# Three attention layers of a twelve-layer decoder: from loops over pairs of sequences to one flow with four heads a step

## The chip, the cores and the metric

The kernel runs on one core of a Trainium2 chip. The metric is the device time of one execution in microseconds (us), taken as the median of several. Inside the core five engines run side by side and are tied together by semaphores: TensorE (PE, with its weight loads PEld) for matrix products, VectorE (DVE), ScalarE (ACT), GpSimd (POOL), and SyncE (SP), which issues transfers here. TensorE writes to PSUM alone, a memory of eight banks of 512 float32 columns on 128 partitions. VectorE and ScalarE read PSUM; GpSimd does not touch it here.

## The reference

The input `x` is 8 sequences of 256 tokens by 256 features. It passes through twelve residual layers, each `x = x + layer(layernorm(x), ...)`. Three of them are concerned here, and they are numbered as in the kernel:

```
layer 0: 16 heads of width 16, 4 key/value groups, masked: key j seen by query i when i-128 < j <= i
layer 1:  8 heads of width 32, keys and values from a context of 256 tokens by 192 features
layer 6: 16 heads of width 16, not masked

q = h @ Wq + bq;  k = kv @ Wk + bk;  v = kv @ Wv + bv        (split into heads)
scores = q k^T / sqrt(width)                                 (per head 256 x 256)
out = softmax(scores) v;   x = x + out @ Wo + bo
```

The other nine (a time-mixing layer, a normalised attention, an attention over selected tokens, four attentions with heads of width 64 and two expert layers) are computed as before. Everything is float32, apart from the masks, which are bfloat16.

## The kernel before, in words

All activations stay on chip in `X`. The layers run one after another, and each ends in a barrier of all engines. Each engine's instructions are written out by hand in one list, and the order in the list is the order in which the engine takes them; only semaphores (`wait_ge`) hold it back.

Layers 0, 1 and 6 are computed by `attention`. It loops over four pairs of sequences, with a barrier at the end of each (L695 in the rows). One pass of the loop is:

1. The projections of q, k and v of both sequences (L846, L849, L856), each brought out of PSUM by ScalarE or VectorE. Nothing else can run yet.
2. A pipeline of steps, two heads each: 16 steps for 16 heads, 8 steps for 8. In step s TensorE computes the scores of two heads (L883, in layer 0 on top of a mask product at L876) into banks 0 and 1 or banks 2 and 3 in turn, then transposes the probabilities of step s-1 (L900), then multiplies the transposed probabilities of step s-2 by the values (L940). VectorE takes the maxima over the keys, one instruction a head (L1067). ScalarE takes the exponentials, two a head, each of which also sums its row (L794). The transposed probabilities come back through one VectorE copy (L1074) and one ScalarE copy (L803).
3. A tail: the last steps without new scores, then the transposes for the next pair (L619) and the output projection (L909), which VectorE adds to `X` (L1094).

Sums are inverted by VectorE (L1080), spread over columns by GpSimd (L736), transposed by TensorE (L948), and multiplied onto the head outputs (L1104), which ScalarE has first copied out of PSUM (L811, tile `ob`). The layer norm of the next pair is spread over the steps of the present one.

A head of width 16 or 32 takes 32 of the 128 rows of TensorE when scores are computed, and 32 of the 128 columns when values are multiplied. `place` gives the heads of a step different row groups. Each float32 product stands as two MATMUL instructions in the profile.

Four other attention layers (4, 7, 9, 10) are computed by `flow`, which has no loop over pairs: the steps run through all eight sequences, and the projections of the next sequence ("items") are put between the steps.

## Time and profile before

| | |
|---|---|
| median of 3 runs | 3706.22 us (3701.68 to 3711.76) |
| the profiled execution | 3712.42 us |
| its span in the trace | 3710.4 us |
| PE busy | 3218.6 us (87%) |
| PE weight loads busy | 2082.5 us (56%) |
| VectorE busy | 1863.0 us (50%) |
| ScalarE busy | 1417.8 us (38%) |
| GpSimd busy | 215.5 us (6%) |
| granted TensorE clock, mean | 0.902 of full speed |

"Busy" is the share of the span in which an engine has an instruction under way. Matrix products overlap, so that the time from the start of one to the start of the next is shorter than the duration given for one. A row of a timeline gives start, duration, engine, line, operation, the tile written and the tile read, shapes and how many instructions were merged, and in brackets how long the engine had been idle and what released it.

### The profile page before, as it was taken

Reading aid. Unit: us, or ns where it says so; the run is one execution under the profiler, and the core shown is the slowest. Engines: PE = TensorE matmul, PEld = TensorE weight load, DVE = VectorE, ACT = ScalarE, POOL = GpSimd, SP = SyncE. Lnnn points to the kernel's source line nnn. Section 1 sums busy time; section 2 is a strip of 40 time slices with the busy share of each in tenths; the row PEclk is TensorE's granted clock in tenths of the full one; section 3 lists DMA queues with packets and bytes.
Section 4 is the critical chain, followed back from the end, with each engine's and each line's share of the span. In section 5 each row is a group of like instructions: output and inputs, shape, how many; then the busy total and the mean of one; then the engine's idle time right before and its main releaser. Section 6 shows DMA issues by size and latency. Waiting matters only on the chain. (4 is left out here: it accounts for less than half of the span.)

```text
span 3710.4 us, 48639 instructions
## 1 busy us (share of the span) xinstructions
PE 3218.6 (87%) x17264; PEld 2082.5 (56%) x17292; DVE 1863.0 (50%) x4547; ACT 1417.8 (38%) x4738; POOL 215.5 (6%) x282
## 2 busy tenths in 40 slices
PE   7998876888899997879999999988999999962994
PEld 4555544444666664445556666664566666651662
DVE  5565575453555664436564556525555555652002
ACT  4554432332344542326564445400244444520110
POOL 1000001000000000000000000000000000013003
PEclk9999986886999996559999999998999999975997
DMA  1000001000000000010000000040000000041112
GB/s 49 0 0 17 9 17 47 0 0 0 22 3 5 3 1 15 0 47 1 0 0 32 3 5 3 7 198 0 25 1 1 1 2 14 5 181 48 57 57 79
DMA packets 22296, 88.56 MB, mean 24 GB/s; under 512 B 2479, under 2 KB 15502, under 8 KB 18689
## 3 DMA queue, kind: packets, MB, share of 16 engines
q1 hardware_dynamic: 19072, 79.04, 5.6%
q0 software_dynamic: 3072, 7.50, 0.7%
q8 instruction: 95, 1.56, 0.2%
q14 instruction: 57, 0.46, 0.0%
HBM read 72.74 MB, written 14.68 MB: 24 GB/s over the span
## 5 line engine op out<-in xcount | busy, mean ns | idle before, releaser
L794 ACT ACTIVATE Pb<-ps,nm 128x256 f32<-128x256 f32 (+1 forms) x768 | 326.3, 437 | 265.0 <-DVE nm L1067 183.0
L1361 ACT ACTIVATE Pb<-ps,nm 128x256 f32<-128x256 f32 (+1 forms) x896 | 397.2, 462 | 5.9 <-DVE nm L1447 4.7
L1067 DVE TENSOR_REDUCE nm<-ps 128x2 f32<-128x512 f32 (+1 forms) x448 | 236.3, 571 | 125.1 <-PE ps L883 123.5
L1353 ACT ACTIVATE PT<-ps 128x512 f32<-128x512 f32 (+1 forms) x224 | 126.9, 567 | 444.0 <-PE ps L1406 444.0
L1447 DVE TENSOR_REDUCE nm<-ps 128x2 f32<-128x512 f32 x320 | 205.9, 685 | 116.1 <-PE ps L1393 116.0
L1421 PE MATMUL ps<-PT,work 128*64 128x256 f32 (+1 forms) x1792 | 229.2, 376 | 37.2 <-DVE PT L1453 33.1
L900 PE MATMUL ps<-ident,Pb 128*128 128x128 f32 x1280 | 217.2, 299 | 37.1 <-ACT Pb L794 18.8
L1393 PE MATMUL ps<-work 64*128 64x256 f32 (+1 forms) x1792 | 240.6, 387 | 3.5 <-ACT Pb L1361 3.5
L1406 PE MATMUL ps<-ident,Pb 128*128 128x128 f32 x1664 | 230.7, 280 | 10.5 <-DVE Pb L1469 9.7
L1249 PE MATMUL ps<-hT,arena 128*128 128x256 f32 x896 | 220.2, 392 | 0.3 <-ACT hT L1291 0.2
L1406 PEld LDWEIGHTS ps<-ident,Pb 128*128 128x128 f32 x1664 | 178.0, 141 | 73.8 <-issue 33.5
L1393 PEld LDWEIGHTS ps<-work 64*128 64x128 f32 x1792 | 154.3, 186 | 106.7 <-issue 86.4
L883 PE MATMUL ps<-work 32*128 32x256 f32 (+1 forms) x1536 | 210.1, 394 | 0.0
L900 PEld LDWEIGHTS ps<-ident,Pb 128*128 128x128 f32 x1280 | 143.3, 147 | 118.1 <-ACT Pb L794 61.7
L1266 PE MATMUL ps<-arena,work 128*128 128x256 f32 x896 | 203.5, 380 | 2.3 <-ACT work L1369 2.3
L1469 DVE TENSOR_TENSOR Pb<-Pb,rs 128x1024 f32<-128x1024 f32 x160 | 196.0, 1225 | 5.5
L1421 PEld LDWEIGHTS ps<-PT,work 128*64 128x64 f32 x1792 | 112.2, 136 | 149.7 <-issue 119.7
L940 PE MATMUL ps<-PT,work 128*32 128x256 f32 (+1 forms) x1536 | 195.8, 376 | 0.0
L1361 ACT ACTIVATION_READ_ACCUMULATOR Pb<-ps,nm 128x1 f32 x896 | 190.4, 213 | 0.0
L1249 PEld LDWEIGHTS ps<-hT,arena 128*128 128x128 f32 x896 | 166.4, 194 | 35.7 <-issue 14.2
L1266 PEld LDWEIGHTS ps<-arena,work 128*128 128x128 f32 x896 | 166.9, 190 | 27.2 <-issue 6.0
L883 PEld LDWEIGHTS ps<-work 32*128 32x128 f32 x1536 | 126.8, 201 | 80.3 <-issue 40.5
(293 smaller groups left out, 4984.2 us busy)
## 6 DMA issues: line engine op xcount, KB each, us to landing
work<-moe SPq DMA_DIRECT2D x10, 2048.0 KB, 27.2
arena<-moe SPq DMA_DIRECT2D x6, 2048.0 KB, 13.7
arena<-w SPq DMA_DIRECT2D x2, 4224.0 KB, 12.9
cT<-ctxT SPq DMA_DIRECT2D x24, 192.0 KB, 2.9
arena<-w SPq DMA_DIRECT2D x1, 4096.0 KB, 12.1
xb<-work SPq DMA_DIRECT2D x2, 2048.0 KB, 9.1
Pb<-xb SPq DMA_DIRECT2D x8, 512.0 KB, 4.8
arena<-w SPq DMA_DIRECT2D x2, 1282.0 KB, 5.5
```

The costliest lines, as they stand in the source:

```text
L794: nc.scalar.activation(k.Pb[:, s % 2, m, 0:keys], k.ps[:, 2 * (s % 2) + j, q * S:q * S + keys], ACT.Exp, bias=k.nm[:, s, m:m + 1], accum_o ...
L883: i = nc.tensor.matmul(k.ps[:, 2 * (s % 2) + j, q * S:q * S + keys], k.QT[rows, qc, a * L.TB + q * P:a * L.TB + (q + 1) * P], KT[rows, c, ...
L900: i = nc.tensor.transpose(k.ps[:, 4 + j, o:o + P], k.Pb[:, u % 2, 2 * j + qt, kt * P:(kt + 1) * P], k.ident[:])
L1067: nc.vector.tensor_reduce(k.nm[:, s, 2 * j:2 * j + L.nt], src, AX.X, ALU.max, negate=True).then_inc(k.negmax_ready, 1)
L1249: i = nc.tensor.matmul(out[:, x * S:(x + 1) * S], wq[:, m, (c + x) * P:(c + x + 1) * P], k.hT[:, m, a * S:(a + 1) * S], start=m == 0, stop ...
L1266: i = nc.tensor.matmul(out[:, 0:D], OT[u % 4][:, m, c * P:(c + 1) * P], wo[:, m, :], start=m == 0, stop=m == L.NC - 1)
L1361: nc.scalar.activation(probs(g, j, qt), k.ps[:, j, lo:hi], ACT.Exp, bias=k.nm[:, g % 16, m:m + 1], accum_out=k.sums[:, g % 16, m:m + 1]).t ...
L1393: m = nc.tensor.matmul(k.ps[:, j, lo:hi], QT[a][rows, i, qt * P:(qt + 1) * P], KT[a][rows, i, 0:hi - lo], start=not masked, stop=True, ski ...
L1406: m = nc.tensor.transpose(k.ps[:, 4 + j, n * P:(n + 1) * P], probs(s, j, qt)[:, kt * P:(kt + 1) * P], k.ident[:])
L1421: m = nc.tensor.matmul(k.ps[j * L.dh:(j + 1) * L.dh, 6, q0:S], V[u % 2][:, kt, (2 * i + j) * L.dh:(2 * i + j + 1) * L.dh], k.PT[:, s % 2, ...
L1447: m = nc.vector.tensor_reduce(k.nm[:, g % 16, 2 * j:2 * j + 2], src.rearrange("p (q n) -> p q n", q=2), AX.X, ALU.max, negate=True)
L1469: m = nc.vector.tensor_tensor(x, x, r.unsqueeze(2).to_broadcast([P, 4, S]), ALU.mult)
```

## The change

A new function `fours` computes layers 0, 1 and 6. It is one flow through all eight sequences with one barrier before it and one after. A step has four heads. Their scores go to banks 0 to 3, which are written again in the next step (before, two sets of two banks took turns). One VectorE instruction takes the maxima of two heads, reading two neighbouring banks. The four heads share one accumulation of head outputs in bank 6; bank 7 takes the items one at a time.

With 16 heads a sequence has four steps (32 in the layer), with 8 heads two (16 in the layer). The items of sequence u+1 and the output projection ("o") of sequence u-1 are placed as follows; "first" is behind the transposes of the step before, "second" at the end of the step.

| | first place | second place |
|---|---|---|
| 16 heads, step 0 | k | |
| 16 heads, step 1 | q | |
| 16 heads, step 2 | v | |
| 16 heads, step 3 | | o, hT |
| 8 heads, step 0 | k | q |
| 8 heads, step 1 | v | o, hT |

"hT" are the transposes of the normalised input. Each item waits until the one before it has left bank 7. The masks are built in the work area at the start, and only their packed form `triangle` of 384 columns is kept, one for each kind of mask; layer 0's mask product is 4 times 384 columns a step of four heads instead of 2 times 512 a step of two. Two more copies and a wait stand on GpSimd at the start. Weights are packed in plain head order for these layers.

The core of the diff (in the order ScalarE, TensorE, VectorE, behind the placing of the items):

```
+    def pieces(self, u, i):
+        if u % 2 == 0:
+            return [x for x in range(5, 7) if (x - 5) * (self.NSU // 2) // 2 == i]
+        return [x for x in range(5) if x * self.NSU // 5 == i]
...
+    def tensor_item(pe, n):
+        kind, u, engine = F_.items[n]
+        out = k.ps[:, F_.bank(n), :]
+        if n > F_.first:
+            engine = F_.items[n - 1][2]
+            pe.wait_ge(k.copied_v if engine == "v" else k.copied_a, F_.copied(n, engine))
...
+            for g in range(GT + 1):
+                if g:
+                    act.wait_ge(k.pT_ready, 4 * g - 1)
+                    nc.scalar.activation(PT[:, 2, 0:used], k.ps[:, 4, 0:used], ACT.Copy).then_inc(k.pT_copied_a, 1)
+                ended = F_.ended(g)
...
+                    for r in range(4):
+                        if r == 3 and ended:
+                            values(act, ended)
+                        act.wait_ge(k.negmax_ready, 2 * g + r // 2 + 1)
+                        if g:
+                            act.wait_ge(k.pT_ready, 4 * (g - 1) + r + 1)
+                        for qt in range(2):
+                            m = 2 * r + qt
+                            lo, hi = columns(qt)
+                            nc.scalar.activation(Pb[:, r, lo:hi], k.ps[:, r, lo:hi], ACT.Exp,
+                                                 bias=nm[:, g % 8, m:m + 1],
+                                                 accum_out=sums[:, g % 8, m:m + 1]).then_inc(k.probs_ready, 1)
+                    act.wait_ge(k.pT_ready, 4 * g + 2)
+                    nc.scalar.activation(PT[:, 1, 0:used], k.ps[:, 5, 0:used], ACT.Copy).then_inc(k.pT_copied_a, 1)
+                for half in range(2):
+                    for n in F_.slot(g, half):
+                        scalar_item(act, n)
...
+                    if g:
+                        pe.wait_ge(k.probs_ready, 8 * g)
...
+                    for qt in (1, 0):
+                        lo, hi = columns(qt)
+                        for r in range(4):
+                            rows = slice(32 * r, 32 * (r + 1))
+                            m = nc.tensor.matmul(k.ps[:, r, lo:hi], QT[a][rows, i, qt * P:(qt + 1) * P],
+                                                 KT[a][rows, i // parts, 0:hi - lo], start=not masked, stop=True,
+                                                 skip_group_check=masked)
...
+            def negmax(g, r):
+                dve.wait_ge(k.scores_ready, 4 * g + r + 2)
+                src = k.ps[:, r:r + 2, :]
+                to = nm[:, g % 8, 2 * r:2 * r + 4].rearrange("p (r q) -> p r q", q=2)
...
+                    m = nc.vector.tensor_reduce(to, src.rearrange("p r (q n) -> p r q n", q=2), AX.X, ALU.max,
+                                                negate=True)
...
+            for n in F_.at[-1]:
+                vector_item(dve, n)
+            for piece in range(5):
+                norm_part(dve, 1, piece)
...
+FOURS = (0, 1, 6)
+            elif n in FOURS:
+                fours(k, n)
```

How the change moves instructions is seen in layer 1. First TensorE before, in the middle of the loop over pairs: scores (L883), transposes (L900), values (L940) and the transposes of the inverted sums (L948), two heads a step.

```order
L883 MATMUL ps<-work 128x256 [waits probs_ready]
L883 MATMUL ps<-work 128x256 x3
L900 MATMUL ps<-ident,Pb 128x128 [waits pT_copied_v,probs_ready]
L900 MATMUL ps<-ident,Pb 128x128 x3
L900 MATMUL ps<-ident,Pb 128x128 [waits pT_copied_a,probs_ready]
L900 MATMUL ps<-ident,Pb 128x128 x3
L940 MATMUL ps<-PT,work 32x256 [waits pT_copied_v]
L940 MATMUL ps<-PT,work 32x256
L940 MATMUL ps<-PT,work 32x256 [waits pT_copied_a]
L940 MATMUL ps<-PT,work 32x256
L948 MATMUL ps<-ident,rexp 128x128 [waits rexp_ready]
L948 MATMUL ps<-ident,rexp 128x128
```

Then TensorE now, from the item k of a sequence's first step to the scores of its second step. L1616 is the item k and, further down, the item q; L1833 are the values, L1840 the inverted sums, L1786 the transposes and L1808 the scores.

```order
L1616 MATMUL ps<-cT,arena 128x256 [waits ctx_odd,copied_a]
L1616 MATMUL ps<-cT,arena 128x256 x3
L1833 MATMUL ps<-PT,work 32x256 [waits pT_copied_a,pT_copied_v,av_normed]
L1833 MATMUL ps<-PT,work 32x256 x7
L1840 MATMUL ps<-ident,rexp 128x128 [waits rexp_ready]
L1840 MATMUL ps<-ident,rexp 128x128
L1786 MATMUL ps<-ident,Pb 128x128 [waits pT_copied_v,probs_ready]
L1786 MATMUL ps<-ident,Pb 128x128 x3
L1616 MATMUL ps<-hT,arena 128x256 [waits copied_a,copied_v]
L1616 MATMUL ps<-hT,arena 128x256 x3
L1808 MATMUL ps<-work 128x256 [waits probs_ready]
L1808 MATMUL ps<-work 128x256 x7
```

Scores and values now come eight products at a time. The item q, which waits for a ScalarE copy (`copied_a`), stands in front of the next step's scores.

ScalarE before, inside a pair of layer 1: four exponentials (L794), a copy of transposed probabilities (L803), the copy of the head outputs (L811), and the exponentials of the next step.

```order
L794 ACTIVATE Pb,sums<-ps,nm 128x256 [waits negmax_ready]
L794 ACTIVATE Pb,sums<-ps,nm 128x256
L803 ACTIVATE PT<-ps 128x512 [waits av_ready,pT_ready]
L811 ACTIVATE ob<-ps 128x256 [waits av_ready]
L794 ACTIVATE Pb,sums<-ps,nm 128x256 [waits negmax_ready,pT_ready]
L794 ACTIVATE Pb,sums<-ps,nm 128x256
```

ScalarE now, in layer 1 from the third head's exponentials (L1766) to the first of the next step: L1745 copies the head outputs, L1770 and L1752 copy transposed probabilities, L1642 copies the item k and L1647 the item q.

```order
L1766 ACTIVATE Pb,sums<-ps,nm 128x256 [waits pT_ready,negmax_ready]
L1766 ACTIVATE Pb,sums<-ps,nm 128x256
L1745 ACTIVATE ob<-ps 128x256 [waits av_normed,av_ready]
L1766 ACTIVATE Pb,sums<-ps,nm 128x256 [waits pT_ready,negmax_ready]
L1766 ACTIVATE Pb,sums<-ps,nm 128x256
L1770 ACTIVATE PT<-ps 128x512 [waits pT_ready]
L1642 ACTIVATE work<-ps,arena 128x256 [waits prod_ready]
L1642 ACTIVATE work<-ps,arena 128x256
L1647 ACTIVATE work<-ps,bqm,hm 128x256 [waits prod_ready]
L1647 ACTIVATE work<-ps,bqm,hm 128x256
L1752 ACTIVATE PT<-ps 128x512 [waits pT_ready]
```

The copy of the head outputs now stands between the exponentials of the third and the fourth head of one step, and the copies of the items stand behind all eight exponentials.

## Rows read from the trace of the kernel before

**Rows 1.** Layers 0, 1, 6: length, busy of five engines, clock, DMA share, GB/s.
```profile
0.00:290.20 290.20, 255.03 (x1772) 149.56 (x1800) 168.91 (x401) 154.62 (x614) 24.52 (x62) 0.98 0.04 16
290.20:487.90 197.70, 172.06 (x1024) 106.20 (x1024) 105.50 (x259) 93.83 (x320) 18.52 (x36) 0.94 0.04 12
1650.60:1953.10 302.50, 279.17 (x1800) 172.75 (x1800) 172.68 (x377) 173.84 (x613) 18.29 (x36) 0.95 0.04 15
```

**Rows 2.** Timeline of TensorE between two pairs of layer 0.
```profile
77.02 0.85 PE L940 MATMUL ps<-PT,work 128*32 128x256 f32 x8
...
82.31 1.89 PE L909 MATMUL ps<-arena,work 128*128 128x256 f32 x8
86.37 5.40 PE L846 MATMUL ps<-hT,arena 128*128 128x512 f32 x8 [2.16 <-PEq L210]
...
97.29 0.92 PE L883 MATMUL ps<-work 32*128 32x128 f32 x8
```

**Rows 3.** Timeline of TensorE, one step of two heads in layer 6.
```profile
1701.53 1.13 PE L883 MATMUL ps<-work 32*128 32x256 f32 x8
1702.60 1.09 PE L900 MATMUL ps<-ident,Pb 128*128 128x128 f32 x8
1703.62 1.06 PE L940 MATMUL ps<-PT,work 128*32 128x256 f32 x8
1704.61 0.48 PE L883 MATMUL ps<-work 32*128 32x256 f32 x2
```

**Rows 4.** Timeline, first scores of layer 1: two steps' heads at once.
```profile
306.30 1.16 PE L883 MATMUL ps<-work 32*128 32x256 f32 x16
307.47 0.69 DVE L1067 TENSOR_REDUCE nm<-ps 128x2 f32<-128x512 f32 x1 [0.63 <-PE ps L883]
```

**Rows 5.** Timeline of VectorE and ScalarE, one step in layer 1.
```profile
330.58 1.29 DVE L1067 TENSOR_REDUCE nm<-ps 128x2 f32<-128x512 f32 x2 [1.08 <-PE ps L883]
331.37 0.47 ACT L794 ACTIVATE Pb<-ps,nm 128x256 f32<-128x256 f32 x1 [0.66 <-DVE nm L1067]
...
332.28 0.47 ACT L794 ACTIVATE Pb<-ps,nm 128x256 f32<-128x256 f32 x1
332.64 0.21 ACT L794 ACTIVATION_READ_ACCUMULATOR Pb<-ps,nm 128x1 f32 x1
332.73 0.48 ACT L794 ACTIVATE Pb<-ps,nm 128x256 f32<-128x256 f32 x1
```

**Rows 6.** The page's costliest groups: a VectorE operation over 1024 elements.
```profile
L1469 DVE TENSOR_TENSOR Pb<-Pb,rs 128x1024 f32<-128x1024 f32 x160 | 196.0, 1225 | 5.5
```

**Rows 7.** Groups by form in layer 6: what one instruction takes.
```profile
L1067 DVE TENSOR_REDUCE nm<-ps 128x2 f32<-128x512 f32 x124 | 79.5, 685 | 42.3 <-PE ps L883 41.8
L1074 DVE COPY PT<-ps 128x512 f32<-128x512 f32 x64 | 43.7, 682 | 4.4 <-PE ps L900 4.1
L803 ACT ACTIVATE PT<-ps 128x512 f32<-128x512 f32 x64 | 38.9, 608 | 3.2 <-PE ps L900 3.2
...
L811 ACT ACTIVATE ob<-ps 128x256 f32<-128x256 f32 x16 | 6.4, 399 | 5.1 <-PE ps L940 5.1
```

**Rows 8.** Timeline, starts of layer 0, of layer 6's scores, and of layer 10.
```profile
12.32 1.94 PE L619 MATMUL ps<-ident,h 128*128 128x128 f32 x8 [12.32 <-PEq L282]
...
1671.12 2.00 PE L883 MATMUL ps<-work 32*128 32x256 f32 x16
...
3060.57 1.94 PE L1243 MATMUL ps<-ident,h 128*128 128x128 f32 x8 [3.06 <-PEq L210]
...
3074.88 1.13 PE L1393 MATMUL ps<-work 64*128 64x256 f32 x8
```

**Rows 9.** Layers 3, 5, 10: length, TensorE busy, clock, DMA share, GB/s.
```profile
725.80:770.20 44.40, 38.06 (x225) 0.87 0.00 0
1436.00:1487.00 51.00, 38.41 (x175) 0.60 0.00 1
3077.60:3306.30 228.70, 205.71 (x1186) 0.98 0.05 18
```

More of the change, by code:

```diff
@@ L49, in __init__ @@
         self.parts = 2 if dh == 16 else 1
-        self.order = [2 * g + j for j in range(2) for g in range(4)] if dh == 16 else list(range(self.per))
+        fours = dh == 16 and not normed and not selected
+        self.order = [2 * g + j for j in range(2) for g in range(4)] if dh == 16 and not fours else list(range(self.per))
         self.rows = max(dh, 32)
@@ L273, in _ @@
                                     channel_multiplier=-1).then_inc(k.consts, 1)
-            nc.gpsimd.tensor_copy(k.triangle[:, 0:S], k.mask["causal"][:, 1, :])
-            nc.gpsimd.tensor_copy(k.triangle[:, S:S + P], k.mask["causal"][:, 0, 0:P])
+            pool.wait_ge(k.consts, 20)
+            for m in ("causal", "window"):
+                nc.gpsimd.tensor_copy(k.triangle[m][:, 0:S], k.mask[m][:, 1, :])
+                nc.gpsimd.tensor_copy(k.triangle[m][:, S:S + P], k.mask[m][:, 0, 0:P])
     k.clear()
@@ L1386, in _ @@
                         for j in range(2):
-                            nc.tensor.matmul(k.ps[:, j, 0:used], k.identb[:], k.triangle[:],
+                            nc.tensor.matmul(k.ps[:, j, 0:used], k.identb[:], k.triangle[L.mask][:],
                                              start=True, stop=False, skip_group_check=True)
@@ L1477, in _, with __init__, ended, slot @@
                 vector_item(dve, n)
+    k.clear()
+class Fours:
+    def __init__(self, L):
+        self.NSU = L.H // 4
+        self.parts = L.parts
+        self.GT = B * self.NSU
+        self.items = []
+        self.at = {}
+        for u in range(-1, B):
+            plan = {}
+            if u < 0:
+                plan[-1] = [("hT", 0), ("hT", 1), ("k", 0), ("q", 0), ("v", 0)]
+            else:
+                for kind, v, slot in (("k", u + 1, 0), ("q", u + 1, 1 if self.NSU == 2 else 2),
+                                      ("v", u + 1, 2 if self.NSU == 2 else 4), ("o", u - 1, 2 * self.NSU - 1),
+                                      ("hT", u + 2, 2 * self.NSU - 1)):
+                    if 0 <= v < B:
+                        plan.setdefault(2 * u * self.NSU + slot, []).append((kind, v))
+            for slot in sorted(plan):
+                for kind, v in plan[slot]:
+                    self.at.setdefault(slot, []).append(len(self.items))
+                    self.items.append((kind, v, {"hT": "a", "k": "a", "q": "a", "v": "v", "o": "v"}[kind]))
+        self.first = len(self.at[-1])
+        self.last = len(self.items)
+        self.items.append(("o", B - 1, "v"))
+    def ended(self, g):
+        return g // self.parts if g % self.parts == 0 else 0
+    def slot(self, g, half):
+        return self.at.get(2 * g + half, []) if g < self.GT else []
+    def bank(self, n):
+        return n if n < self.first else 7
+    def copied(self, n, engine):
+        return sum(1 for s in self.items[0:n] if s[2] == engine)
+    def ends(self, kinds, u):
+        return max(n for n, s in enumerate(self.items) if s[0] in kinds and s[1] == u) + 1
+    def pieces(self, u, i):
+        if u % 2 == 0:
+            return [x for x in range(5, 7) if (x - 5) * (self.NSU // 2) // 2 == i]
+        return [x for x in range(5) if x * self.NSU // 5 == i]
```

291 lines of the change are left out of this document (289 added, 2 removed).

## The prediction

> **What bounds the kernel now.** I read the busy time of the three layers first, then TensorE's timeline inside and between pairs, then VectorE and ScalarE in one step. The three layers take 290.2 us (with the start of the program), 197.7 and 302.5, and TensorE is busy for 255.0, 172.1 and 279.2 of them; no other engine passes 174 [rows 1]. Inside a pair TensorE sets the pace: scores start at 1701.53, transposes at 1702.60, values at 1703.62 and the next scores at 1704.61, so a step of two heads is 3.08 us, and 6.16 for four heads [rows 3]. Between pairs nothing overlaps: in layer 0 the last values start at 77.02 and the first scores of the next pair at 97.29 (with their mask product just ahead): 20.3 us, of which 3 are a step's own work, and this four times a layer [rows 2]. There are 64, 32 and 64 steps. By steps alone the layers would be some 195, 99 and 197 us; the rest is start, gaps and tails. So the question is what a four-head step costs once the gaps are gone.
>
> **The chain through one step of four heads, layer 6.** Scores, maxima and exponentials can't overlap with the next step's, since banks 0 to 3 are used again.
> - Scores: sixteen products over four row groups took 1.16 us, where eight over two took 1.13, and the reduction began 0.01 after them [rows 3, 4]. I take 1.17. The other bound is twice the eight, 2.2.
> - Maxima of two heads in one instruction: not in this trace. One head's 512 elements take 685 ns, two in a row 1.29 us; another VectorE operation over 1024 takes 1225 ns [rows 5 to 7]. Bounds: 0.69 (the second bank free) and 1.37 (twice one). I take 1.22, nearest in length. The third and fourth head's lies beside exponentials.
> - Exponentials: each starts 0.45 after the one before, the last ends with its read-out after 0.57 [rows 5]. Eight: 3.72. The first starts 0.1 after its maxima; TensorE restarts 0.1 after the last (estimate, by the same latency).
> - Sum: 0.1 + 1.17 + 1.22 + 0.1 + 3.72 = 6.31 us, against 6.16 before. Taken alone, the step gains nothing.
>
> Beside it must fit: scores 1.07, transposes 1.03, one item of eight products 1.8 (L909: 1.89 to its end [rows 2]), values 1.0, transposes 1.03: 5.9 us. A first-place item is therefore hidden. Two things are not.
> - The copy of head outputs stands between the third and fourth head's exponentials. With an item ahead, values end at about 4.9 us and the inverted sums at 5.3; ScalarE would reach the copy at 5.2, waits to 5.5, copies 0.4 [rows 7] and has 1.0 left: the step is 7.0, every second step.
> - "o" and "hT" in step 3 stand on TensorE ahead of the next scores. Transposes end at 5.4, o at 7.1; bank 7 must be emptied by VectorE (0.69, as one 512-element operation [rows 7]) before hT (0.9), so the next scores start at 9.2.
>
> A sequence is 7.0 + 6.3 + 7.1 + 9.2 = 29.6 us, eight are 237. The first sequence has no o and the last no items: -6.7. Pieces of the layer norm on VectorE that run past the point where maxima could start: +3 (estimate, 0 to 8). Steps of layer 6: 233.5 us.
>
> Layer 0 has 128 and 256 keys instead of 256 twice. Its mask product adds 0.75 ahead of scores, the maxima are shorter (1.0), the exponentials are 3.3, and item v is short: 7.2 + 6.2 + 6.6 + 8.95 = 28.95, in all 231.5 - 6.5 + 3 = 228 us.
>
> Layer 1 has five items on two steps. In the first step item q waits until ScalarE has copied item k, and that copy stands behind all exponentials: those end at 6.8, the copy of transposed probabilities 0.6 and k's two copies 0.9 make 8.3, q takes 1.8: 10.1 us. In the second, o waits for VectorE's copy of v (7.7), ends at 9.5, hT follows the addition: 11.5 us. Two steps 21.6, eight sequences 173, less 10.6 for the ends: 162 us.
>
> **Ends of the layers.** A flow's start is 14.3 us in layer 10 from the first transposes to the first scores [rows 8]. Mine have fewer items but a short block and all of a layer norm ahead of the first maxima: 15 after 12.3 in layer 0; 17.3 from layer 0's end in layer 1; in layer 6, where the scores started 20.5 after the layer before, 22 [rows 1, 8]. A tail is 7.9 from last values to the last addition (77.02 to 82.31, 1.89, 0.69) [rows 2, 7].
>
> | us | before | after |
> |---|---|---|
> | layer 0 | 290.2 | 12.3 + 15 + 228 + 7.9 = 263.2 |
> | layer 1 | 197.7 | 17.3 + 162 + 7.9 = 187.2 |
> | layer 6 | 302.5 | 22 + 233.5 + 7.9 = 263.4 |
>
> That is 27.0 + 10.5 + 39.1 = 76.6 us less. Against it I set 6.6 us for the clock: it was 0.98, 0.94 and 0.95 in the three layers [rows 1], and TensorE now waits in every step. Memory sets (half as long), GpSimd's extra copies (behind VectorE's first layer norm) and the transfers of the context, now halves but issued a sequence ahead, I cost at nothing; uncovered they would be 1 to 3 us in all. So -70: 3712.4 becomes 3642 for a profiled execution. That execution stood 6.2 above the median of 3706.2, so I forecast 3636.
>
> The rows show that with two sets of banks a step is 3.08 us and TensorE has hardly any pause, and that the new step's chain is 6.31 with one set. The Trainium skill (Perfetto Trace Analysis, Optimizing Tensor Performance, Matmuls) says that independent groups should rotate through different banks so that the evacuation of one overlaps the products of the next, which speaks against this change. By that rule alone each step would be 0.15 us longer than the two it replaces, 12 us over 80 steps; by the rows the gaps between pairs are worth more.
>
> **Rivals.**
> 1. *TensorE falls to 1.2 GHz and stays there.* For: layer 5, with short products and pauses, ran a 51 us stretch at a mean of 0.60, and layer 3, where TensorE alternates with exponentials, 44 us at 0.87; against: layer 10 ran 229 us at 0.98 with TensorE busy for 206 [rows 9]. In layers 0 and 6 I expect it busy for 80 to 85%, in layer 1 for some 75%, where it would fall first. There, at half speed, the two steps become 16.5 and 18 us (scores 2.1, transposes 1.75 each, items 3.5, values 2, each behind the waits above): 34.5 - 21.6 = 12.9 us over eight sequences, +103. Time: 3636 + 103 = 3739, slower than before. It decides from about 70 us lost, which is two thirds of layer 1, or some 14 steps of layers 0 and 6 at +5 us. The skill (TensorE: Matmul & The Clock Gate, The HAM clock gate) says that the throttled state is the default and activity releases it; which level each layer gets no row can say.
> 2. *The pace stays with TensorE and nothing waits.* If o, hT and the item waits cost no more than their products, 64 steps fall from about 7.3 to 6.4 and layer 1 loses another 25: -80, time 3555. For it: flows such as layer 10 keep TensorE busy for 90% [rows 9]. Against it: bank 7 holds one item, and each copy stands late on its engine.
> 3. *The four streams don't run side by side in a step.* Scores on the path +1.0, values +1.0 in part: +80 to +120 over 80 steps, time about 3730. Rows 4 speak against it for scores; for values over four column groups I have no full row.
> 4. *Waits that I missed take a further 0.9 us a step.* 80 steps: the gain is gone, 3706. Against: the step has one chain, and it is priced by rows.
>
> **How the numbers follow.** Forecast 0.70 (3600 to 3665 as its own range, by 0.3 us either way for 80 steps and the bounds of the starts); rival 1 0.11; rival 2 0.08; rival 3 0.04; rival 4 0.07. A difference of 0.3% (11 us) is about what a measurement of this kernel tells from none. Faster: 0.70 + 0.08 + small falls of the clock (0.02 of rival 1) + 0.03 of rival 4 = 0.83; the same 0.05; slower 0.12. The range leaves out most of rival 2 and of rivals 1 and 3: 3590 to 3695.
>
> **What would show it.** Right: in layers 0 and 6 about 7.2 and 7.4 us from one step's first scores to the next's, every fourth step near 9 with o and hT ahead of the scores; in layer 1 steps of 10 and 11.5 in turn, with TensorE idle before item q until a ScalarE copy; a two-bank maximum of 1.2 us; scores of four heads in about 1.2; the three layers near 263, 187 and 263 us. Wrong: a granted clock under 0.9 in any of the three; eight score products ending 2 us after they start; steps of layer 6 over 8 us or at 6.3 throughout; layer 1 slower than before.

## The result and the profile after

| | before | after |
|---|---|---|
| median (runs) | 3706.43 us (3701.68 to 3711.76, 4) | 3581.47 us (3578.06 to 3583.06, 4) |
| ratio, 95% interval | | 0.967 (0.9641 to 0.9698) |
| the profiled execution, its span | 3712.42, 3710.4 us | 3581.41, 3579.7 us |
| granted TensorE clock, mean | 0.902 | 0.907 |

The change takes off 125 us. The forecast was 3636, in a range from 3590 to 3695: the sign was right, the size 54.5 us short, and the time lies below the range.

Windows of the profile after over layers 0, 1 and 6, with the columns of [rows 1]:

```profile
0.00:249.52 249.52, 194.42 (x1856) 140.10 (x1856) 141.16 (x388) 165.99 (x649) 25.57 (x65) 0.99 0.05 19
249.52:429.90 180.38, 140.69 (x1088) 102.78 (x1088) 94.72 (x212) 102.12 (x344) 17.77 (x36) 0.95 0.05 14
1571.40:1820.92 249.52, 206.44 (x1856) 148.89 (x1856) 156.12 (x300) 184.56 (x648) 18.75 (x37) 0.96 0.05 19
```

Against [rows 1] the layers lose 40.7, 17.3 and 53.0 us: 111.0 together, where 76.6 were forecast. TensorE's clock did not fall (0.99, 0.95, 0.96 for 0.98, 0.94, 0.95), although TensorE is now busy for only 78 to 83% of a layer. ScalarE's share rose to 74% in layer 6 (57% before).

One four-head step of layer 6 in the timeline after (the first of a sequence; the loads of weights and most read-outs are left out). It answers to [rows 3, 5]:

```profile
1646.18 1.15 PE L1808 MATMUL ps<-work 32*128 32x256 f32 x16
...
1647.38 1.22 DVE L1865 TENSOR_REDUCE nm<-ps 128x4 f32<-128x1024 f32 x1 [1.85 <-PE ps L1808]
...
1648.64 0.47 ACT L1766 ACTIVATE Pb<-ps,nm 128x256 f32<-128x256 f32 x1
...
1650.00 1.07 PE L1833 MATMUL ps<-PT,work 128*32 128x256 f32 x16
...
1651.01 0.44 PE L1840 MATMUL ps<-ident,rexp 128*128 128x128 f32 x2
...
1651.48 0.38 ACT L1745 ACTIVATE ob<-ps 128x256 f32<-128x256 f32 x1
...
1652.83 0.71 PE L1808 MATMUL ps<-work 32*128 32x256 f32 x8 [0.51 <-ACT Pb L1766]
```

The maxima and the copy of head outputs as groups of layer 6, against [rows 7]:

```profile
L1865 DVE TENSOR_REDUCE nm<-ps 128x4 f32<-128x1024 f32 x64 | 77.7, 1216 | 26.3 <-PE ps L1808 26.3
...
L1745 ACT ACTIVATE ob<-ps 128x256 f32<-128x256 f32 x16 | 6.1, 384 | 3.7 <-PE ps L1840 3.7
```

Read the timeline by starts: scores at 0, maxima at 1.20, exponentials at 2.46, the copy of head outputs at 5.30, the next scores at 6.65. Sixteen products over four row groups run in 1.15 us (1.17 in the forecast), the two-bank maximum is 1.22, as forecast. The next scores wait for ScalarE's last exponential, as said.

The last 20 us lie where nothing was changed. Windows over layer 3, before (first block) and after; then two of its four passes after (a pass is a loop over one pair, from first scores to first scores); then a stretch at half clock, which starts 9 us ahead of the second of these passes and runs into it, and the part of that stretch in which TensorE is never idle:

```profile
580.20:941.10 360.90, 288.26 (x1384) 161.56 (x1384) 165.14 (x452) 104.29 (x209) 34.68 (x44) 0.74 0.03 12
```

```profile
522.00:863.00 341.00, 267.40 (x1384) 152.61 (x1384) 165.46 (x452) 104.19 (x209) 34.68 (x44) 0.79 0.03 13
560.90:639.10 78.20, 61.74 (x346) 35.75 (x346) 39.54 (x106) 25.83 (x52) 8.03 (x10) 0.85 0.00 1
715.90:813.40 97.50, 82.12 (x344) 44.39 (x344) 39.54 (x106) 25.93 (x52) 8.04 (x10) 0.66 0.00 0
706.90:761.50 54.60, 49.24 (x198) 25.60 (x200) 13.62 (x31) 14.78 (x27) 1.98 (x5) 0.50 0.00 0
717.10:761.40 44.30, 44.30 (x180) 21.22 (x178) 7.30 (x17) 12.92 (x24) 0.00 (x0) 0.50 0.00 0
```

The same instructions take 78 or 97.5 us, by whether the granted clock stays at 1.2 GHz for 54.6 us on end. It stays there although TensorE is busy without a pause for the last 44 us of them. Before, two of layer 3's passes were long; after, one.

### The profile page after: what moved, and what is told of

The parts are those of the page before. It is cut to its first block and busy times, and to the rows that moved or that the text cites. A ratio compares the mean times of both kernels' runs of the same rounds, so it can differ in the third digit from the quotient of the medians.

```text
span 3579.7 us, 48514 instructions
## 1 busy us (share of the span) xinstructions
PE 3031.0 (85%) x17468; PEld 2034.9 (57%) x17468; DVE 1807.9 (51%) x4409; ACT 1448.1 (40%) x4832; POOL 216.5 (6%) x286
## 3 DMA queue, kind: packets, MB, share of 16 engines
q8 instruction: 125, 2.05, 0.2%
## 5 line engine op out<-in xcount | busy, mean ns | idle before, releaser
L1365 ACT ACTIVATE Pb<-ps,nm 128x256 f32<-128x256 f32 (+1 forms) x896 | 397.3, 463 | 5.9 <-DVE nm L1451 4.7
L1766 ACT ACTIVATE Pb<-ps,nm 128x256 f32<-128x256 f32 (+1 forms) x640 | 281.0, 464 | 26.1 <-DVE nm L1865 15.0
L1410 PE MATMUL ps<-ident,Pb 128*128 128x128 f32 x1664 | 230.7, 280 | 10.7 <-DVE Pb L1473 9.9
L1410 PEld LDWEIGHTS ps<-ident,Pb 128*128 128x128 f32 x1664 | 178.0, 141 | 74.0 <-issue 33.5
L1786 PE MATMUL ps<-ident,Pb 128*128 128x128 f32 x1152 | 163.3, 283 | 10.0 <-ACT Pb L1766 10.0
L1265 PE MATMUL ps<-arena,cT 96*128 96x512 f32 x320 | 154.0, 607 | 0.0
L1260 PE MATMUL ps<-cT,arena 96*128 96x256 f32 x640 | 152.5, 383 | 0.0
L1786 PEld LDWEIGHTS ps<-ident,Pb 128*128 128x128 f32 x1152 | 128.2, 144 | 42.7 <-issue 27.3
L1295 ACT ACTIVATE work<-ps 128x512 f32<-128x512 f32 x154 | 93.2, 606 | 139.8 <-PE ps L1265 85.1
L1865 DVE TENSOR_REDUCE nm<-ps 128x4 f32<-128x1024 f32 x96 | 116.7, 1217 | 62.1 <-PE ps L1808 62.1
## 6 DMA issues: line engine op xcount, KB each, us to landing
work<-moe SPq DMA_DIRECT2D x10, 2048.0 KB, 27.5
```

The lines of the kernel that those rows point to most:

```text
L1260: i = nc.tensor.matmul(out[:, x * S:(x + 1) * S], wk[:, m, (c + x) * P:(c + x + 1) * P], kv_in[0:kr, m, a * S:(a + 1) * S], start=m == 0, ...
L1265: i = nc.tensor.matmul(out, kv_in[0:kr, m, a * S + t * P:a * S + (t + 1) * P], wv[:, m, c0:c0 + BANK], start=m == 0, stop=m == KD - 1)
L1365: nc.scalar.activation(probs(g, j, qt), k.ps[:, j, lo:hi], ACT.Exp, bias=k.nm[:, g % 16, m:m + 1], accum_out=k.sums[:, g % 16, m:m + 1]).t ...
L1410: m = nc.tensor.transpose(k.ps[:, 4 + j, n * P:(n + 1) * P], probs(s, j, qt)[:, kt * P:(kt + 1) * P], k.ident[:])
L1766: nc.scalar.activation(Pb[:, r, lo:hi], k.ps[:, r, lo:hi], ACT.Exp, bias=nm[:, g % 8, m:m + 1], accum_out=sums[:, g % 8, m:m + 1]).then_in ...
L1786: m = nc.tensor.transpose(k.ps[:, 4 + r % 2, n * P:(n + 1) * P], Pb[:, r, lo + kt * P:lo + (kt + 1) * P], k.ident[:])
```

## The experiments

The same chip ran the kernel before beside each group. A layer's length below is read from one issue of weights to the next; for the kernel after it gives 249.1, 180.4 and 249.4.

| kernel | median us (runs) | ratio to before, 95% | layer 0 | layer 1 | layer 3 | layer 6 |
|---|---|---|---|---|---|---|
| before | 3706.4 (4) | | 289.9 | 197.7 | 360.9 | 302.5 |
| after | 3581.5 (4) | 0.967, 0.9641 to 0.9698 | 249.1 | 180.4 | 341.1 | 249.4 |
| only0 | 3664.4 (4) | 0.9885, 0.9835 to 0.9936 | 248.1 | 200.3 | 360.7 | 294.7 |
| only1 | 3698.2 (10) | 0.9961, 0.9922 to 0.9999 | 290.4 | 183.4 | 366.1 | 300.9 |
| only6 | 3659.5 (4) | 0.9873, 0.9822 to 0.9923 | 290.8 | 198.3 | 360.7 | 248.0 |
| pause5 | 3699.1 (10) | 0.9989, 0.996 to 1.0018 | 287.8 | 198.3 | 340.7 | 299.0 |
| bunched | 3762.6 (4) | 1.0138, 1.0107 to 1.0169 | 325.4 | 206.8 | 340.5 | 334.3 |
| single_pair | 3584.1 (4) | 0.9656, 0.9642 to 0.967 | 251.8 | 180.5 | 341.2 | 249.4 |
| single_own | 3571.9 (4) | 0.9633, 0.9617 to 0.9649 | 242.6 | 180.4 | 341.2 | 246.0 |
| k_on_v | 3605.5 (5) | 0.9726, 0.9692 to 0.976 | 248.8 | 179.1 | 341.7 | 248.1 |
| norm_late | 3585.5 (4) | 0.966, 0.9629 to 0.9692 | 247.2 | 176.5 | 361.2 | 245.5 |
| early | 3534.1 (4) | 0.9522, 0.9509 to 0.9535 | 239.8 | 154.0 | 341.1 | 235.7 |
| early_ob | 3548.5 (4) | 0.956, 0.9546 to 0.9573 | 231.9 | 155.2 | 361.2 | 232.6 |
| best | 3539.8 (4) | 0.9543, 0.9528 to 0.9559 | 231.5 | 152.1 | 361.4 | 228.6 |
| best_p1 | 3518.2 (5) | 0.9485, 0.9469 to 0.95 | 232.7 | 151.3 | 363.2 | 228.8 |
| best_own | 3514.2 (6) | 0.949, 0.9456 to 0.9525 | 225.2 | 151.6 | 341.2 | 222.2 |
| best_own_p3 | 3510.6 (7) | 0.9469, 0.9444 to 0.9494 | 226.2 | 152.1 | 360.6 | 222.2 |

The layers are those of the one profiled execution, the medians of all executions, and the executions of some kernels lie in two groups (more on this below). Of k_on_v the profiled one took 3582.5 us and the other four 3602.0 to 3608.4. So compare the layers rather than the medians.

### One layer at a time

In only0, only1 and only6 the flow is used for one of the three layers:

```diff
-FOURS = (0, 1, 6)
+FOURS = (0,)          # (1,) and (6,) in the other two
```

Only1 and only6 also keep the two masks in tiles of their own.

> The four-head flow in layer 0 alone; the other two attention layers go two heads a step as before. Theory (each layer's gain is its own, read from its steps): layer 0's stretch is 249.5 us as in the changed kernel, 40.7 less than before; layer 1 and the late one keep 197.7 and 302.5. The total is 3706 - 41 = 3665 us if layer 3, whose code is the same, keeps its two long passes, and 20 us less or more if the clock's fall lands otherwise there. Rival (the gains hang together, through the clock or the loads of weights): layer 0's stretch is off 249.5 by more than 5 us, or layers 1 and 6 change.

> The four-head flow in layer 1 alone. Theory of local gains: its stretch is 180.4 us, 17.3 less than before, the total 3706 - 17 = 3689 us, and 20 us less or more by layer 3's passes. Rival: it is nearer to the forecast 187, and the rest of what was seen came from the layers around it.

> The four-head flow in the late masked layer alone, with the masks in tiles of their own. Theory of local gains: its stretch is 249.5 us, 53.0 less than before, total 3706 - 53 = 3653 us; layer 3 lies ahead of it and is as before, two long passes, 360.9 us. Rival: layer 3 is shorter here too, so its 20 us come from something other than what ran ahead of it.

Against before, the layers of their own lose 41.8, 14.3 and 54.5 us (40.8, 17.3 and 53.1 in the kernel with all three). These gains add up, 110.6 for 111.2, which speaks for local gains. But a layer with the old code is not a fixed length either. Layer 6, which is not masked (the expectation of only6 has that wrong), is 302.5 us before, at a clock of 0.95, and 294.7 in only0, with the same code at a clock of 0.98:

```profile
1611.18:1905.89 294.71, 271.08 (x1800) 169.01 (x1800) 172.79 (x378) 173.84 (x613) 18.29 (x36) 0.98 0.04 15
```

That is the change in an untouched layer which only0's rival named, 7.8 us, and layer 1 was 2.6 longer there at a clock of 0.91. So the 53 us of layer 6 hold up to 8 that belong to the execution of before they are measured against. Only0 and only6 leave layer 3 at 360.7, so what each saves ahead of it or behind it does not shorten it by itself. In only1 its first pass was longer still, 366.1 in all.

### Layer 3 alone

pause5 is the kernel before, with five fills on VectorE between two barriers:

```diff
+            if n == 3:
+                pause(k, 5)      # five memsets of 2048 columns of k.W
             weights(k, n)
```

> The kernel before, with five fills of one work area on VectorE (about 9 us) put ahead of layer 3 and no other change. Theory (how many of layer 3's four passes are long is a matter of when the pass starts against the fall of the granted clock): layer 3's length moves by a multiple of about 20 us from 360.9, and the total is 3706 + 10 and -20, -40 or +20 with it. Rival (layer 3 gained for another reason, such as what the four-head layers leave behind in memory or on the queues): layer 3 stays at 360.9 +- 2 and the total is 3716.

Layer 3 of it:

```profile
591.60:932.30 340.70, 267.44 (x1384) 152.58 (x1384) 165.22 (x452) 104.20 (x209) 34.66 (x44) 0.79 0.03 13
```

A delay of 12 us (9 were expected) makes layer 3 20.2 us shorter, with no other change to the kernel. The clock goes from 0.74 to 0.79, as in the kernel after. So the 20 us need no four-head flow. Whether it is the moment of layer 3's start that decides, or TensorE's longer rest ahead of it, this run does not separate. Executions of one kernel seem to differ by it as well. Nineteen of before, run beside this group, lay at 3678.5 to 3680.8 (five) and 3707 to 3716 (fourteen); best_p1 took 3541.5 when profiled, with 363.2 us in layer 3, and 3517.8 to 3520.2 in four other executions. Before's two groups are 29 us apart, more than one pass's 20, and no trace of its lower group was taken: that part is argued, not shown. Layer 6's 7.8 us are one place where the rest may lie.

### What the gain is made of

bunched puts the items k, q and v at the end of a sequence too, with o and the transposes of h:

```diff
-for kind, v, slot in (("k", u + 1, 0), ("q", u + 1, 1 if self.NSU == 2 else 2),
-                      ("v", u + 1, 2 if self.NSU == 2 else 4), ("o", u - 1, 2 * self.NSU - 1),
+for kind, v, slot in (("k", u + 1, 2 * self.NSU - 1), ("q", u + 1, 2 * self.NSU - 1),
+                      ("v", u + 1, 2 * self.NSU - 1), ("o", u - 1, 2 * self.NSU - 1),
```

> The changed kernel with all five product items of a sequence (k, q, v, o, transposes of h) at the end of the sequence's last step, none beside the other steps. Theory (the gain of the change is that projections lie beside the exponentials of a step; a step itself is no faster than two of before): three products of 1.8 us and their copies, some 2.6 us each, come onto the chain once a sequence, the last step of layers 0 and 6 is about 16 us, the others stay at 6.2 to 7.1: +7.5 x 14 = +105, layer 1 +20, so 3706 us, no faster than before the change. Rival (a large part of the gain comes from something else, the loops and barriers gone): it stays 60 us or more faster than before, under 3650.

It is slower than the kernel before: the layers are 76, 26 and 85 us longer than after, 187 for the 125 expected. TensorE in the last step of a sequence, layer 6:

```profile
1752.95 1.89 PE L1616 MATMUL ps<-hT,arena 128*128 128x256 f32 x8
1755.77 1.99 PE L1616 MATMUL ps<-hT,arena 128*128 128x256 f32 x8 [0.93 <-ACT work L1642]
1759.79 2.56 PE L1621 MATMUL ps<-arena,hT 128*128 128x256 f32 x8 [2.02 <-ACT work L1647]
1763.33 3.78 PE L1627 MATMUL ps<-arena,work 128*128 128x256 f32 x8 [0.98 <-DVE work L1680]
1767.97 1.11 PE L1606 MATMUL ps<-ident,h 128*128 128x128 f32 x4 [0.85 <-DVE X L1662]
```

Five items in a row, from the second on each waiting for the copy of the one before it out of bank 7, and the step is 21.1 us where 16 were expected. The other steps stay at 6.2 to 7.7 once the first sequence is past. The granted clock over the layer, and over the middle of that step:

```profile
1673.20:2007.40 334.20, 234.25 (x1856) 162.74 (x1856) 157.34 (x300) 186.03 (x648) 18.73 (x37) 0.88 0.04 14
1756.90:1767.90 11.00, 7.21 (x21) 4.57 (x19) 1.56 (x5) 1.93 (x4) 0.00 (x0) 0.69 0.00 0
```

TensorE waits, the clock falls, and v takes 2.56 and o 3.78 us where each takes 1.89 at 2.4 GHz: 2.6 of the 5.1 us by which the step is longer than expected. Without the projections beside the exponentials nothing is left of the gain, so it lies in their place; the four-head steps bring none (6.27 us and more for 6.16). No run puts the items beside two-head steps, so what that would have given stays open.

### The two-bank maximum

single_pair does it as two one-bank instructions under the same wait and release; single_own gives each its own:

```diff
-                dve.wait_ge(k.scores_ready, 4 * g + r + 2)
-                src = k.ps[:, r:r + 2, :]
+                for x in range(r, r + 2):
+                    dve.wait_ge(k.scores_ready, 4 * g + x + 1)
+                    src = k.ps[:, x, :]
...
-                        act.wait_ge(k.negmax_ready, 2 * g + r // 2 + 1)
+                        act.wait_ge(k.negmax_ready, 4 * g + r + 1)
```

> The changed kernel with two one-bank maxima in place of each two-bank one, under the same single wait and the same single release. Theory (the two-bank instruction saves one fixed cost of a DVE instruction on the chain): each step is 0.10 to 0.15 us longer, 80 steps: +8 to +12 us, 3591. Rival (the maxima are covered by ScalarE's work of the last step): 0 +- 2.

> The changed kernel with one-bank maxima, each with a wait and a release of its own, so that the first head's exponentials need not wait for the second head's maxima. Theory (after a step's scores ScalarE waits for the maxima, and the step's chain begins with the first of them): the first exponentials start about 0.5 us earlier in each step, up to -0.5 x 80 = -40 us if nothing else holds ScalarE. Rival (ScalarE's copy of the last step's transposed probabilities, which stands ahead of the exponentials, comes later than the first maximum): 0 +- 3 us, and the two-bank instruction is worth nothing by itself.

single_pair: +2.6 us by the medians, +2.7 in layer 0 (0.13 in three steps of four), nothing in the lengths of layers 1 and 6 (a later sequence of layer 6 is 0.14 longer, 28.52 for 28.37). The direction of the theory, a quarter of its size. single_own is the better kernel: 9.6 us less by the medians, 6.5 and 3.4 of them in layers 0 and 6. Neither size that was expected of it came: not 40 and not 0. Step 2 of a sequence in layer 0, after and then single_own:

```profile
88.54 0.94 PE L1808 MATMUL ps<-work 32*128 32x256 f32 x16
...
89.54 1.02 DVE L1863 TENSOR_REDUCE nm<-ps 128x2 f32<-128x512 f32 x2 [1.13 <-PE ps L1808]
89.99 0.49 ACT L1752 ACTIVATE PT<-ps 128x384 f32<-128x384 f32 x1 [1.15 <-PE ps L1786]
...
90.59 0.37 ACT L1766 ACTIVATE Pb<-ps,nm 128x128 f32<-128x128 f32 x1
```

```profile
85.09 0.94 PE L1808 MATMUL ps<-work 32*128 32x256 f32 x16
...
86.04 1.15 DVE L1864 TENSOR_REDUCE nm<-ps 128x1 f32<-128x256 f32 x4 [1.09 <-PE ps L1808]
86.54 0.49 ACT L1752 ACTIVATE PT<-ps 128x384 f32<-128x384 f32 x1 [1.15 <-PE ps L1786]
...
86.93 0.36 ACT L1766 ACTIVATE Pb<-ps,nm 128x128 f32<-128x128 f32 x1
```

The first exponential starts 2.05 us after the scores, against 1.84. After, it starts as the maxima of both heads end, at 2.02. In single_own one head's maxima take half of the 1.15 us that the row of four has, so they are ready some 0.5 us earlier, but ScalarE is then still in the copy of the last step's probabilities, which starts at 1.45 in both. That step is 6.32 us in single_pair, 6.19 after and 5.97 in single_own: one instruction over two banks saves 0.13 and spends 0.35 on the wait, while the steps that an item delays show little of the second: 6.66 us in step 1 of all three kernels, 8.32, 8.19 and 8.15 in step 4.

### Where the rest of a step goes

early lets VectorE take an item of a step's first place ahead of the copy of probabilities, moves o to the first place of step 3, and has VectorE copy k in layer 1. k_on_v does the last alone, early_ob also moves the copy of head outputs behind all exponentials, norm_late moves five layer norm pieces behind step 0.

```diff
-"v", u + 1, ...), ("o", u - 1, 2 * self.NSU - 1),
+"v", u + 1, ...), ("o", u - 1, 3 if self.NSU == 2 else 6),
...
                     negmax(g, 2)
+                    for x in F_.slot(g, 0):
+                        vector_item(dve, x)
                     dve.wait_ge(k.pT_ready, 4 * g + 1)
```

> The changed kernel with its product items moved: VectorE takes an item of a step's first place right after the maxima of heads 2 and 3, with 16 heads the output projection stands in step 3's first place and the transposes of h in its second, and in layer 1 VectorE copies k instead of ScalarE. Theory (what a step still waits for beyond its seven dependent instructions is the copy of an item, done late on its engine): the step of 8.2 to 8.9 us with two items falls to about 7.0 in layers 0 and 6, -1.2 x 16 = -19 us in the two together, and layer 1's pair of steps from 20.65 to 19.6, -8; total 3581 - 27 = 3554, -+20 by the long passes of layer 3. Rival (the step's end is set by the chain through ScalarE's exponentials and copies, items lie beside it): layer stretches stay within 2 us of 249.1, 180.4, 249.4.

> The changed kernel, with item k of layer 1 copied by VectorE and not by ScalarE, nothing else moved. Theory (item q waited for k's copy, which stood behind all eight exponentials; with early items the whole pair of steps fell from 20.65 to 17.1, and this copy is the first step's part of it): the first step falls from 9.79 to about 7.8, layer 1 by 8 x 2 = 16 us to 164, the second step stays at 10.85. Rival (the copy on VectorE stands behind the product of the head outputs and is as late as before): 180 +- 2, and the gain of the early kernel came from the place of the items in VectorE's row.

> As the last, and ScalarE's copy of the two value products moved from between the third and the fourth head's exponentials to behind all eight. Theory: the copy is 0.35 us on the chain of ScalarE in every step that ends a chunk (32 in layers 0 and 6, 16 in layer 1), so a further -11 to -17 us. Rival: what it frees on ScalarE is lost on the way to VectorE's product and the next chunk, which stands behind it: 0, or slower by as much.

> The changed kernel with the five pieces of the second pair's layer norm moved from ahead of the first maxima to behind step 0's copies. Theory (in the start of a layer the first maxima wait for VectorE's layer norm, not for the scores: in the late layer the scores are issued at 13.7 us and the maxima begin at 18.2): the first maxima begin 1.7 us earlier in layer 0 and up to 4 us earlier in the late one, and each layer loses 1 to 4 us, -6 in all. Rival (the same pieces then hold up step 0 or 1 by as much): 0.

early: 47.4 us under the kernel after, where 27 were expected: 9.3 in layer 0 and 13.7 in layer 6 (19 expected), 26.4 in layer 1 (8 expected). Step 4 falls to 6.27 us in layer 0 and 6.37 in layer 6, from 8.19 and 8.4 to 8.9; layer 1's two steps from 9.79 and 10.85 to 7.80 and 9.31. k_on_v explains the size in layer 1. Timelines of its first step after, in k_on_v and in early (k's product, the row that copies k, q's product):

```profile
309.34 1.89 PE L1616 MATMUL ps<-cT,arena 96*128 96x256 f32 x8
...
314.29 0.85 ACT L1642 ACTIVATE work<-ps,arena 128x256 f32<-128x256 f32 x2
315.20 1.99 PE L1616 MATMUL ps<-hT,arena 128*128 128x256 f32 x8 [1.73 <-ACT work L1642]
```

```profile
308.96 1.89 PE L1616 MATMUL ps<-cT,arena 96*128 96x256 f32 x8
...
313.63 0.87 DVE L1667 TENSOR_SCALAR work<-ps,arena 128x256 f32<-128x256 f32 x2
...
314.56 1.99 PE L1616 MATMUL ps<-hT,arena 128*128 128x256 f32 x8 [1.46 <-DVE work L1667]
```

```profile
308.50 1.89 PE L1616 MATMUL ps<-cT,arena 96*128 96x256 f32 x8
...
310.63 0.86 DVE L1667 TENSOR_SCALAR work<-ps,arena 128x256 f32<-128x256 f32 x2
...
312.47 1.89 PE L1616 MATMUL ps<-hT,arena 128*128 128x256 f32 x8
```

k's product ends after 1.9 us in all three. Its copy begins 4.95 us after the product's start on ScalarE, 4.67 on VectorE at its old place, 2.13 at the new one. The step is 9.79, 9.53 and 7.80 us. The engine is worth 1.3 us in the layer where 16 were expected, the places of the items the other 25: the rival of k_on_v held. (k copied early on ScalarE was not run.) It is what stands ahead of a copy on its engine that prices an item, and both steps of layer 1 had it.

early_ob takes another 7.9 us off layer 0 and 3.1 off layer 6, with layer 1 1.2 longer: 9.8 in all, a little less than the 11 to 17 expected. Its median is above early's all the same, for layer 3 is 20 us longer (361.2) and layer 5, also unchanged, 2.7. norm_late takes off 1.9, 3.9 and 3.9 us, 9.7 for the 6 expected, and again meets the long layer 3 when profiled (3596.2 us; two other executions took 3573.3 and 3574.8).

best joins the three moves (the late copy of head outputs in layers 0 and 6 only), best_own adds single_own's maxima; best_p1 and best_own_p3 put one and three fills ahead of layer 3.

> The three moves together: items early, layer norm pieces behind step 0, and the copy of value products behind the exponentials in layers 0 and 6 only. Theory (they shorten different waits and add up): layer 0 239.8 - 8 - 2 = 230 us, layer 1 154.0 - 4 = 150, the late layer 235.7 - 3 - 4 = 229; total 3511 us, or 3531 if layer 3 has two long passes (361 us) instead of one (341). Rival (they share a wait): layer 0 stays above 235 and the total above 3520 with layer 3 at 341.

> The same with one fill on VectorE (about 3 us with its barriers) ahead of layer 3. Theory (a pass of layer 3 is 20 us longer or not by the moment at which it starts): layer 3 is 341 or 361 us and may differ from the kernel without the fill, all else equal within 1 us beside the 3 us. Rival (the length of layer 3 is a matter of what the layers ahead did): it is the same in both.

> Early items, late layer norm and late copy of the value products, with one-bank maxima of own waits and releases. Theory (now hardly a step waits for an item, so the 0.22 us that an own release gave in such steps comes in nearly all 64 steps of layers 0 and 6 and some of layer 1): -14 us against 3518 (one long pass in layer 3) or 3540 (two), so 3504 or 3526. Rival (the pace has passed to TensorE, whose products and transposes of a step take 5.9 us, or to ScalarE's eight exponentials and two copies): less than -5.

> The same with three fills (about 7 us with barriers) ahead of layer 3. Theory: layer 3 is 341 or 361 us by the moment of its start, so this differs from the kernel without fills by +7 alone or by +7 and 20 us either way. Rival: always +7.

The moves add up: 231.5, 152.1 and 228.6, within 2 us of the sums. In time best came to 3539.8 where 3531 was expected with the long layer 3: 2.6 us of that are the longer layer 5. With own releases, layers 0 and 6 lose a further 6.3 and 6.4, 12.7 where 14 were expected. Windows over layer 0 of best_own, over one sequence (four steps) of it, and over three steps of its last sequence, which have no item beside them:

```profile
0.00:225.45 225.45, 189.82 (x1856) 138.71 (x1856) 148.39 (x516) 162.49 (x649) 25.59 (x65) 1.00 0.06 21
75.80:99.80 24.00, 23.13 (x235) 17.04 (x234) 16.80 (x55) 20.12 (x82) 3.38 (x5) 1.00 0.01 1
201.60:219.50 17.90, 14.09 (x155) 10.06 (x155) 11.02 (x34) 12.59 (x55) 0.91 (x4) 1.00 0.00 1
```

And TensorE's mask product, which stands ahead of the scores, in one of those last steps:

```profile
206.85 0.82 PE L1810 MATMUL ps<-triangle_window,identb 128*128 128x384 bf16 x4 [0.63 <-ACT Pb L1772]
```

A sequence of layer 0 is 24.0 us, 27.5 in the kernel after, and TensorE is busy for 96% of it. It does not set the pace for that: without items the steps are 5.97 us as well, TensorE is busy for only 79% of them and waits 0.63 us for the last exponential. The step's own chain sets the pace, and the items now fit beside it. The fills show the two lengths of layer 3 once more (341.2 without, 360.6 with three). But best_own's own six executions lie at 3502.5 to 3505.0 and 3523.3 to 3532.4, so a start can't be chosen by a fill with certainty; what decides between two executions of one kernel stays open. Best_own, at 3502.5 us with one long pass, beats both kernels.

## Why the prediction was right in kind and short in size

Three steps of the forecast failed. It put the layers that were not changed at nothing, and layer 3 gave 19.9 us. It charged 6.6 us for a fall of the clock that did not come. And it priced the starts, steps and tails of the new flow 34.4 us too high (13.8, 12.3 and 8.3). The profiled execution was forecast at 3642 and took 3581.4. The 60.6 us between them, by the forecast's own terms (first scores, last values and last addition read from the timeline after):

| us | layer 0 | layer 1 | layer 6 | off by |
|---|---|---|---|---|
| start to first scores, forecast | 27.3 | 17.3 | 22 | |
| measured | 25.7 | 13.4 | 13.7 | -13.8 |
| steps, forecast | 228 | 162 | 233.5 | |
| measured | 218.8 | 161.8 | 230.6 | -12.3 |
| tail, forecast | 7.9 | 7.9 | 7.9 | |
| measured | 5.0 | 5.2 | 5.2 | -8.3 |

That is 34.4, the clock's 6.6 was not spent, and layer 3 gave 19.9. The unchanged rest moved by less than 1 in all (layer 5 by 2.3 down, layers 4 and 7 by 1 up). (In the medians 6 us less is missing, since the profiled execution of before stood 6 above its median and that of after stands on it.)

- **The chain of a step.** Right: 6.31 us forecast for a bare step, 6.27 to 6.39 measured in layer 6. The scores were put at 1.17 and took 1.15, the maximum at 1.22 and took 1.22, eight exponentials at 3.72 and took 3.75.
- **The copy of head outputs.** Mis-sized: ScalarE was to wait for it and the step to be 7.0. The inverted sums are ready 5.27 us into the step and ScalarE comes to the copy at 5.30, so it waits for nothing: 6.65 in the first step of a sequence. The third is 7.05, near the forecast's 7.1, and early_ob takes the two to 6.25 and 6.48.
- **o and the transposes of h.** 8.95 and 9.2 forecast, 8.19 and 8.4 to 8.9 measured. The mechanism is the one named: in layer 6, o starts at 5.5, bank 7 is emptied by VectorE at 7.5 to 8.2, and four transposes of 0.6 us (0.9 in the forecast) stand before the scores at 8.87. early removes the wait and the step is 6.37.
- **Layer 1.** 10.1 and 11.5 forecast, 9.79 and 10.85 measured, by the wait that was named: q behind ScalarE's copy of k at 7.0 us. The first steps are longer than the forecast's ends allowed, so the sum of the steps came out equal by chance.
- **Starts.** The largest error in the layers. For layer 6 I took the start of the old loop, 20.5 us to its first scores, and added to it. But the old loop projects both sequences of a pair before its first scores, the new flow one. TensorE before, from its projections to the scores of [rows 8], and after, with the first maxima:

```profile
1657.76 6.54 PE L846 MATMUL ps<-hT,arena 128*128 128x512 f32 x8 [3.43 <-PEq L210]
1664.14 3.60 PE L849 MATMUL ps<-hT,arena 128*128 128x512 f32 x8
1667.57 3.62 PE L856 MATMUL ps<-arena,hT 128*128 128x256 f32 x16
```

```profile
1576.47 1.94 PE L1606 MATMUL ps<-ident,h 128*128 128x128 f32 x8 [6.12 <-PEq L212]
1578.24 4.81 PE L1616 MATMUL ps<-hT,arena 128*128 128x256 f32 x16
...
1582.89 1.89 PE L1621 MATMUL ps<-arena,hT 128*128 128x256 f32 x8
1585.07 1.15 PE L1808 MATMUL ps<-work 32*128 32x256 f32 x16 [0.29 <-ACT work L1647]
1585.62 1.40 DVE L326 BATCH_NORM_STATS2 st<-X 128x6 f32<-128x256 f32 x4
...
1589.58 2.35 DVE L1865 TENSOR_REDUCE nm<-ps 128x4 f32<-128x1024 f32 x2
```

  From the first transposes to the first scores it was 18.7 us before and is 8.6 now: the projections took 13.4 (6.8 now), and TensorE stood idle for 3.4 ahead of them. Against that, the transposes begin 5.1 us into the layer, 1.8 before, behind a block with the memory sets, which the forecast put at nothing. The first scores stand at 13.7 and the first maxima at 18.2, behind the layer norm: that wait lies in the first step (9.57 us, and 6.27 in norm_late, where layer 6 is 3.9 us shorter). In layer 0 the two errors nearly cancel: transposes at 16.0 for 12.3, scores 9.7 after them for 15.
- **Tails.** A row was misread. The values at 77.02 of [rows 2], from which the forecast counts 5.3 us to o, are not a pair's last: two steps' values follow at 79.72, 2.6 us ahead of o.

```profile
79.72 1.52 PE L940 MATMUL ps<-PT,work 128*32 128x256 f32 x16
```

  Counted from there the old tail is 5.2 us, and the new one is the same, 5.0 to 5.2; its way from values to o is 2.25. Nearly all of the 8.3 us is this reading. (The gap between pairs is 17.6 us by it and not 20.3.)

```profile
244.51 0.86 PE L1833 MATMUL ps<-PT,work 128*32 128x256 f32 x16 [0.77 <-DVE PT L1885]
...
246.76 1.97 PE L1627 MATMUL ps<-arena,work 128*128 128x256 f32 x8 [1.02 <-DVE work L1893]
```

- **The clock.** The deduction of 6.6 us had no row behind it, and it was not needed: layer 6 ran at 0.96 with TensorE busy for 83% of it. In bunched, busy for 70%, it ran at 0.88. The Trainium skill (TensorE: Matmul & The Clock Gate, The HAM clock gate) has activity release the throttled state, and in these two the trace agrees. In layer 3 it does not: there the clock stayed at 1.2 GHz through 44.3 us in which TensorE was never idle (717.10 to 761.40 above).
- **Layer 3.** No term at all, and this put the time outside the range: with layer 3 as long as before, the median would have been about 3601. [rows 9] showed the clock of 0.87 in a piece of that layer, but it was read as a warning for the new flow and not as a second length of the old one.
- **The rivals.** 1 is refuted by the clock; 3 by scores in 1.15 and values in 1.07 us for sixteen products; 4 by the steps. 2, at 3555, was nearer than my forecast in time, but its mechanism did not hold: waits for items were there, 1.9 us in step 4 of layer 0 and 2.0 and 1.5 in layer 1's two, as early shows. TensorE's pace was not reached by any kernel here; even best_own's steps are those of the chain.

By the rule on rotating banks the forecast had a step 0.15 us longer than the two that it replaces. It is 0.11 longer in layer 6 where nothing else delays it, 6.27 for 6.16. With that rule of the Trainium skill (Perfetto Trace Analysis, Optimizing Tensor Performance, Matmuls) the trace agrees. No run here has the same flow with rotating banks, so its price in this flow is not measured.

## What to carry to other kernels

Where products of the next unit can stand beside a step's exponentials, price each by what is queued ahead of its copy on the engine that empties its bank: moving one copy from the end of VectorE's row to the middle took 1.73 us off a step, the choice of engine 0.26. One instruction for two units made the first unit wait for the second, and on the critical path that cost more (0.35 us a step) than it saved (0.13). Before a difference of a few tens of us is put down to a change, compare the stretches that it does not touch. And before a tail is priced from a timeline, check that its first row is the last of its kind.

## What the hardware showed beside this

- A loop pass with the same instructions took 76.8 to 78.2 us or 97.5, by a stretch of 54.6 us at 1.2 GHz; five fills ahead of it (12 us) changed a layer from two long passes to one. TensorE was never idle in the last 44.3 us of that stretch.
- The old layer 6 took 302.5 us at a clock of 0.95 and 294.7 at 0.98 with the same code, in two kernels.
- 32-row products over four row groups: sixteen in 1.15 us, against eight over two in 1.13 [rows 3]. Over four column groups: sixteen in 1.07, against eight in 1.06 [rows 3].
- A maximum over 1024 elements in two banks took 1216 ns, over 512 in one 685 [rows 7]: two in one save 0.15 us.
